# A T5-style attention beside hard-routed trees: the second normalisation taken from the first one's sums, and the bias table's split and the node biases moved within the head

### What does this kernel compute?

```
xn = (x - mean(x)) / sqrt(var(x) + 1e-5)
attention: softmax(q k^T * scale + bias[bucket(j - i)]) v, then w_proj, b_proj

trees:     mu = mean(xn); sd = std(xn, ddof=1)
           x2 = (xn - mu) / sqrt(sd + 1e-5)            # second normalisation
           node = 0
           8 times: node = 2*node + 1 + (x2 . nw[node] + nb[node] > 0)
           leaf = node - 255
           h = act(x2 . w1[leaf] + b1[leaf]);  result = h . w2[leaf] + b2[leaf]
           q, k, v = three trees (relu) of x2; y = x2 + softmax(q k^T / sqrt(128)) v
           result = y + fourth tree (gelu) of y
out = x + attention + trees
```

### Which lines change?

1. The sum of squares of the second normalisation is no longer measured. With s1 the sum of squares of x - mean, r the first factor and s2 the sum of the scaled row, it is s1 r r - s2 s2 / 128. ACT's second round of 16 squares goes. s2 comes from a DVE sum for tiles 0 to 7 and from the accumulator of ACT's scaling for tiles 8 to 15. There is no subtraction of the second mean: x2 = xn * f + (-mean * f), on ACT in one activation (Identity with scale and bias), on DVE in two operations.
2. `table_high` moves ahead of the end of the first sum of squares, `table_low` behind the copies to `xnT`. The table uses banks 6 and 7, and x2 is transposed into banks 4, 5, 0 and 1.
3. `nb_rows` is loaded earlier on SP, transposed right behind the table's matmuls, and negated on DVE behind `table_high`. The tiny matmuls for `pop` (`ancestors`) move behind the first logits, `pop` itself behind the first two comparisons.
4. POOL does `tree_rows` ahead of the rest of `far_rows`.

```diff
@@ sync
             sp.dma_start(tab_s, table).then_inc(S["d_f"], 16)
+            sp.dma_start(nb_rows, ...).then_inc(S["d_nb"], 16)
...
-            sp.dma_start(nb_rows, ...).then_inc(S["d_n"], 16)
@@ gpsimd
             tree_edges()
+            pool.wait_ge(S["d_far"], 32)
+            pool.wait_ge(S["d_f"], 48)
+            G.tensor_tensor(tab_s, tab_s, far[0:BUCKETS, 0, :], ALU.subtract).then_inc(S["tab_in"], 1)
+            tree_rows()
             far_rows()
-            tree_rows()
@@ vector
             dve.wait_ge(S["d_x"], 16)
-            norm(acc[:], 0, tok(t1))
-            V.tensor_scalar(st[:, 1, :], st[:, 1, :], 1.0 / P, EPS_LN, ALU.mult, ALU.add).then_inc(S["rt_in"], 1)
-            inverse_root(1, 1)
+            for half in halves:
+                then(V.tensor_reduce(st[:, 0, half], acc[:, half, :], X, ALU.add))
+                then(V.tensor_scalar(st[:, 0, half], st[:, 0, half], -1.0 / P, None, ALU.mult))
+                dve.sem_inc(S["ln_m"], 1)
+            V.tensor_tensor(tok(t1), acc[:], st[:, 0, :].unsqueeze(2).to_broadcast([P, NT, P]), ALU.add).then_inc(S["ln_sub"], 1)
+            table_high()
+            dve.wait_ge(S["nbt"], 1)
+            then(V.tensor_scalar(nbT[:]..., ps[:, 5, 0:2 * (NTREE + 1)], -1.0, None, ALU.mult))
+            dve.sem_inc(S["nbt"], 1)
+            dve.wait_ge(S["ln_sq"], 1)
+            V.tensor_scalar(st[:, 4, :], st[:, 1, :], 1.0 / P, EPS_LN, ALU.mult, ALU.add).then_inc(S["rt_in"], 1)
+            inverse_root(4, 1)
...
-            table_high()
+            then(V.tensor_tensor(st[:, 1, :], st[:, 1, :], st[:, 4, :], ALU.mult))
+            then(V.tensor_tensor(st[:, 1, :], st[:, 1, :], st[:, 4, :], ALU.mult))
+            dve.wait_ge(S["ln_out"], 1)
+            then(V.tensor_reduce(st[:, 2, halves[0]], tok(t1)[:, 0:HT], X, ALU.add))
             dve.wait_ge(S["ln_out"], 2)
-            norm(tok(t1), 2, tok(t3))
+            then(V.tensor_tensor(st[:, 3, :], st[:, 2, :], st[:, 2, :], ALU.mult))
+            then(V.scalar_tensor_tensor(st[:, 3, :], st[:, 3, :], -1.0 / P, st[:, 1, :], ALU.mult, ALU.add))
+            then(V.tensor_scalar(st[:, 3, :], st[:, 3, :], 1.0 / (P - 1), None, ALU.mult))
+            dve.sem_inc(S["rt_in"], 1)
+            then(V.tensor_scalar(st[:, 2, :], st[:, 2, :], -1.0 / P, None, ALU.mult))
...
+            then(V.tensor_tensor(st[:, 2, :], st[:, 2, :], st[:, 3, :], ALU.mult))
             dve.sem_inc(S["ln_r"], 1)
+            V.tensor_tensor(xr[:, 0:HT, 0:P], tok(t1)[:, 0:HT], wide(3, halves[0]), ALU.mult).then_inc(S["ln_sub"], 1)
             dve.wait_ge(S["ln_sub"], 2)
+            V.tensor_tensor(xr[:, 0:HT, 0:P], xr[:, 0:HT, 0:P], wide(2, halves[0]), ALU.add).then_inc(S["ln_out"], 1)
             for k in range(4):
                 dve.wait_ge(S["xT_ps"], k + 1)
                 V.tensor_copy(xnT[:, k * NS:(k + 1) * NS], bank(k)).then_inc(S["xnT_sb"], 1)
+            table_low()
@@ scalar (the second of the two rounds)
-                for i in range(NT): ... ACT.Square ... accum_out
+            for i in range(NT // 2, NT):
+                last = A.activation(tok(t1)[:, i], tok(t1)[:, i], ACT.Copy, scale=st[:, 4, i:i + 1], accum_out=st[:, 2, i:i + 1])
...
+                last = A.activation(xr[:, i, 0:P], tok(t1)[:, i], ACT.Identity, scale=st[:, 3, i:i + 1], bias=st[:, 2, i:i + 1])
```

More of the change, by code:

```diff
@@ L211, in build @@
         VB = (2, 3, 4, 5)
+        XB = (4, 5, 0, 1)
         PJ = (1, 0)
@@ L495, in _ @@
             HT = NT // 2
[L497 to L509, removed]
+            rev = ps[0:H, WB:WB + 2, :]
             two = lambda a: a.rearrange("p (a b) -> p a b", a=2)
@@ L665, in _ @@
                     bits_of(i)
+                if i == 0:
+                    dve.wait_ge(S["pop"], 1)
+                    V.tensor_scalar(pop[:], ps[:, PATH_BANKS[0], 0:2], -0.5, -3.0, ALU.mult, ALU.add).then_inc(S["pop"], 1)
                 t, c = divmod(i, CHUNKS)
@@ L972, in _, with transposes @@
             pe.wait_ge(S["d_c"], 32)
-            def transposes(src, b0, done):
-                for k in range(4):
-                    for i in range(4):
-                        last = T.transpose(quarter(b0 + k, i), src(4 * k + i), ident)
-                    last.then_inc(S[done], 1)
-            pe.wait_ge(S["ln_out"], 2)
-            transposes(lambda i: tok(t1)[:, i, :], 0, "xT_ps")
-            pe.wait_ge(S["tab_sb"], 3)
-            pe.wait_ge(S["ln_out"], 4)
-            transposes(lambda i: xr[:, i, 0:P], 4, "xT_ps")
+            n = 2 * (NTREE + 1)
+            pe.wait_ge(S["d_nb"], 16)
+            T.transpose(ps[:, 5, 0:n], nb_rows, cst[0:n, C_ID:C_ID + n]).then_inc(S["nbt"], 1)
+            def transposes(src, banks, halves):
+                for k, b_ in enumerate(banks):
+                    if k % 2 == 0:
+                        pe.wait_ge(S["ln_out"], halves)
+                    if halves == 4 and k >= 2:
+                        pe.wait_ge(S["xnT_sb"], k - 1)
+                    for i in range(4):
+                        last = T.transpose(quarter(b_, i), src(4 * k + i), ident)
+                    last.then_inc(S["xT_ps"], 1)
+            transposes(lambda i: tok(t1)[:, i, :], range(4), 2)
+            pe.wait_ge(S["nbt"], 2)
+            transposes(lambda i: xr[:, i, 0:P], XB, 4)
             nws = [nodes[:, t * NODES:(t + 1) * NODES] for t in range(NTREE)]
@@ L1000, in follow @@
                 pe.wait_ge(S["bit"], 2 * i + 2)
-                if i > 0:
+                if i == 0:
+                    pe.wait_ge(S["pop"], 2)
+                else:
                     pe.wait_ge(S["oh"], 2 * i)
@@ L1038, in _, with ancestors @@
             pe.wait_ge(S["xT_sb"], 4)
-            pe.wait_ge(S["d_n"], 32)
-            pe.wait_ge(S["tc"], 1)
-            for h in range(2):
-                for k in range(2):
-                    last = T.matmul(ps[:, PATH_BANKS[0], h:h + 1], paths[:, k, h * P:(h + 1) * P], cbt[:, 1, 0:1],
-                                    start=k == 0, stop=k == 1)
-            n = 2 * (NTREE + 1)
-            T.transpose(ps[:, PATH_BANKS[0], 2:2 + n], nb_rows, cst[0:n, C_ID:C_ID + n]).then_inc(S["pop"], 1)
-            pe.wait_ge(S["pop"], 2)
+            pe.wait_ge(S["d_n"], 16)
+            def ancestors():
+                pe.wait_ge(S["tc"], 1)
+                pe.wait_ge(S["tab_sb"], 3)
+                for h in range(2):
+                    for k in range(2):
+                        last = T.matmul(ps[:, PATH_BANKS[0], h:h + 1], paths[:, k, h * P:(h + 1) * P], cbt[:, 1, 0:1],
+                                        start=k == 0, stop=k == 1)
+                last.then_inc(S["pop"], 1)
             for i in range(NTREE * CHUNKS + 3):
```

59 lines of the change are left out of this document (26 added, 33 removed).

### Where does the old version spend its time?

The page is one execution under the profiler, slowest core; times in us unless marked ns, Lnnn a source line. Parts: engine busy times, 40 slices in busy tenths (PEclk is TensorE's granted clock), DMA queues, the critical chain, the costliest instruction groups (busy, mean ns, idle before and its releaser), DMA issues.

```text
span 668.3 us, 11751 instructions
## 1 busy us (share of the span) xinstructions
PE 581.6 (87%) x3641; PEld 408.9 (61%) x3641; DVE 414.0 (62%) x967; ACT 354.4 (53%) x762; POOL 274.7 (41%) x288
## 2 busy tenths in 40 slices
PE   2289868999999999999999999988698989988976
PEld 0144457777777777777775656755265667675643
DVE  3856657666666666576766665576867564756730
ACT  4633323655556565555655546423244877786533
POOL 7951776770357870760038300000077800000880
PEclk9889998999999999999999999998789999999988
DMA  7988756785668794886512200000033654542231
GB/s 224 266 170 206 259 144 170 214 218 157 184 192 217 177 210 129 185 193 166 151 41 36 37 0 1 1 1 0 1 111 69 116 135 127 144 122 69 31 49 47
DMA packets 108701, 83.05 MB, mean 124 GB/s; under 512 B 8680, under 2 KB 105840, under 8 KB 108640
## 3 DMA queue, kind: packets, MB, share of 16 engines
q1 hardware_dynamic: 93344, 69.68, 38.8%
q0 software_dynamic: 15104, 12.63, 10.3%
q10 hardware_dynamic: 192, 0.00, 0.0%
HBM read 57.91 MB, written 24.36 MB: 123 GB/s over the span
## 4 chain that ended last, share of the span: by engine, by line
PE 62%; DVE 8%; ACT 8%; issue 5%; SPq 1%; DMA 0%; DVEq 0%; ACTq 0%
PE ps L1095 8%; PE ps L1107 8%; PE ps L1097 8%; PE ps L1084 7%; PE ps L1171 6%; PE ps L1161 6%; PE ps L1070 3%; DVE ps L693 3%; PE ps L1214 2%; PE ps L1228 2%; ACT hr L884 2%; ACT L873 2%; PE ps L1155 2%; PE ps L1166 2%; ACT L884 2%
## 5 line engine op out<-in xcount | busy, mean ns | idle before, releaser
L693 DVE CUSTOM_DVE_ANT_0 ps<-ps,strip 128x512 f32<-128x512 f32 x256 | 177.5, 699 | 110.9 <-PE ps L1084 105.2
L873 ACT ACTIVATE pt<-ps 128x512 f32<-128x512 f32 x256 | 150.6, 600 | 99.0 <-PE ps L1097 96.5
L1095 PE MATMUL ps<-qs,km 128*128 128x512 f32 x256 | 128.4, 501 | 8.7 <-ACT pt L873 7.4
L1084 PE MATMUL ps<-km,qs 128*128 128x512 f32 x256 | 112.1, 442 | 10.9 <-DVE mx L693 7.0
L432 POOL DMA_INDIRECT yt<-ys,slot x48 | 74.5, 1552 | 80.7 <-DMA ys<-yl 66.7
L884 ACT ACTIVATE hr<-ps,wt 128x128 f32<-128x128 f32 x192 | 54.9, 368 | 66.7 <-PE ps L1161 66.6
L1097 PE MATMUL ps<-u_lo,rev_r 128*128 128x220 f32 (+1 forms) x256 | 75.3, 294 | 0.0
L1097 PE MATMUL ps<-u_hi,rev_r 128*128 128x220 f32 (+1 forms) x256 | 73.8, 288 | 0.0
L1095 PEld LDWEIGHTS ps<-qs,km 128*128 128x128 f32 x256 | 49.6, 194 | 34.9 <-ACT pt L873 21.4
L427 POOL DMA_INDIRECT xs<-xr,slot x64 | 62.5, 977 | 19.7 <-issue 18.3
L1107 PE MATMUL ps<-pt,v_aug 128*32 128x512 f32 x512 | 69.9, 619 | 0.7 <-ACT pt L873 0.7
(11 more groups left out here) (227 smaller groups left out, 898.0 us busy)
## 6 DMA issues: line engine op xcount, KB each, us to landing
wt<-in_wl SPq DMA_DIRECT2D x192, 128.5 KB, 2.3
xl<-xs SPq DMA_DIRECT2D x48, 258.0 KB, 3.6
ys<-yl SPq DMA_DIRECT2D x48, 256.0 KB
xs<-mx SPq DMA_DIRECT2D x2, 3096.0 KB, 21.6
strip<-bias_bf SPq DMA_DIRECT2D x1, 3584.0 KB, 37.1
u_hi<-bias_hi SPq DMA_DIRECT2D x1, 2496.0 KB, 15.7
u_lo<-bias_lo SPq DMA_DIRECT2D x1, 2496.0 KB, 28.1
xs<-xr,slot POOLq DMA_INDIRECT x64
```

Of the source, the lines that this page charges most:

```text
L693: V.tensor_tensor_reduce(out=bank(u % 2), in0=bank(u % 2), in1=strip[:, HG * g + j, b0:b0 + NS], scale=1.0, scalar=LOWEST, op0=ALU.add, op ...
L873: A.activation(pt[:, kt % 2, j, :], bank(2 + u % 2), ACT.Exp).then_inc(S["ex"], 1)
L1084: T.matmul(bank(u % 2), qs[:, par, qt * P:(qt + 1) * P], backward(km[:, par, j, :]), start=True, stop=True).then_inc(S["p1"], 1)
L1095: T.matmul(bank(2 + u % 2), km[:, par, j, kt * P:(kt + 1) * P], qs[:, par, :], start=True, stop=False)
```

### What were the times without the change?

| | us |
|---|---|
| median of 3 runs | 673.77 (671.25 to 674.90) |
| the profiled execution's own time | 670.35 |
| its span (first to last instruction) | 668.3 |
| PE busy / DVE / ACT / POOL | 581.6 / 414.0 / 354.4 / 274.7 |

### Did it help?

The kernel now needs 1.1% less time.

| | before | after |
|---|---|---|
| median of the runs, us | 674.02 (669.32 to 679.48, 12 runs) | 665.91 (663.63 to 670.89, 12 runs) |
| the profiled execution's own time | 670.35 | 666.01 |
| its span | 668.3 | 664.2 |

The ratio is 0.989, with a 95% interval of 0.9857 to 0.9923: 1.1% faster, 0.011 x 674 = 7.4 us. The forecast was 666.7, with 662.5 to 671 as its range. The two profiles are only 4.1 us apart in span, since the one of before was taken in a quick execution of its kernel (670.35 beside a median of 674.02) and the one of after in a middling one.

The account below looks back on a forecast made before the run. PE holds the chain, so the start of its main loop decides: first `follow` from 43.82 to 36.7, -7.1 us, other items priced at nothing. From the median, 673.77 - 7.1 = 666.7 us; range 662.5 to 671.

Parts of the forecast that it names:

- What bounds the kernel: Whole kernel: PE holds 62% of the chain; moving the first `follow`, 43.82 to 36.7, moves everything behind it, 7.1 us.
- rival 1: Main loop: head shorter, but the gain is given back on landings; gain 2.9 us, 670.9 us; chance 0.11.
- First normalisation, unchanged: Head up to 18.9: unchanged; the 0.3 us by which DVE is late are covered by ACT's table load.
- Between the outputs: Head, from ACT's first to second output: the second starts at 25.9 instead of 32.40, 6.5 us earlier.
- theory E: Not in the prediction, formed later: a DVE operation stands still beside POOL's wide addition and delays the trees' start.
- The activation with a bias: Head, second output on ACT: same 0.305 us a tile as without bias; dearest reading 0.7 us more.
- The clock: Head, PE's transposes and first logits: up to 1.0 us saved if it holds, up to 1.9 lost if late; neither counted.
- rival 2: Head: the clock and the biased activation both go the dear way; gain 4.5 us, 669.3 us; chance 0.10.
- POOL: POOL in the head: `tree_rows` moved, running from about 11 to 27; first scatter at 57; priced at nothing.
- The loads: Bias table's loads: split ends 4.2 us later, `strip` lands 78.9 to 83.1, needed at 87.0; covered by 4 to 8 us.
- rival 3: Lead-in: the wait on `d_u` takes over; `strip` lands at 96.6, L682 2.5 us later, 676.3 us; chance 0.03.
- Rival 4: Head: accumulating scaling or DVE's two-step output dearer by several us, losing the gain; within 0.02 left for slower and no change.

Follow-up runs that it names:

- norm_only: Kernel before with the new second normalisation alone; table, node biases, tiny matmuls and POOL's order as before: 670.0 us, ratio 0.993.
- warm: Changed kernel plus 16 transposes nobody reads, keeping PE busy between the two transpose groups: 665.18 us, ratio 0.9865.
- after2: Changed kernel unaltered, second profiled execution: 666.62 us, ratio 0.9883.
- before2: Kernel before unaltered, second profiled execution: 675.46 us.
- before3: Kernel before unaltered, third profiled execution: 674.45 us.
- pool_back: Changed kernel with POOL's order put back, `far_rows` ahead of `tree_rows`: 666.68 us, ratio 0.9876.
- after3: Changed kernel unaltered, third profiled execution: 665.78 us, ratio 0.9864.
- best: Changed kernel plus 16 transposes in the head and 24 in the lead-in, DVE doing nine tiles of x2 and ACT seven: 662.75 us, ratio 0.984.
- acc_early: Changed kernel with POOL's wide addition moved directly behind `tree_rows`, beside the second normalisation: 670.15 us, ratio 0.996.
- lead_only: Changed kernel plus 24 transposes nobody reads on PE in the lead-in, ahead of the first scores: 663.8 us, ratio 0.9837.

### Why the forecast held, step by step

**What bounds the kernel: right.** The head shifts all that follows. Between the two first profiles the first `follow` is 2.9 us earlier (3.3 counted from the first sum), the lead-in 3.15, the first attention result 3.85, the end 4.1. Nothing was given back: rival 1 is out.

**First normalisation, unchanged: right.** ACT's first output starts 10.71 behind the first sum, 10.66 before (18.91 - 8.25).

**Between the outputs: right in kind, 0.6 short.** The accumulating scaling takes 3.19 for 8 (19.33 to 22.52), forecast 3.13. ACT's second output starts 18.26 behind the first sum, forecast 17.65. About half of the 0.6 lies ahead of the root's input (4.05 behind ACT's first output, forecast 3.79) and half behind it (3.50, forecast 3.23). The small steps on DVE cost more than the 0.21 each: L541 took 0.64, so DVE and not ACT ended last there. POOL beside it:

```profile
19.75 1.39 POOL L401 TENSOR_TENSOR b_pT<-b_pT,ks 128x256 bf16<-128x256 bf16 x1
```

This operation takes 0.67 the next time (22.26). It began while DVE's L540 ran (19.38 to 20.61), and L541 ended with it, at 21.16. So theory E on a small scale fits the unaltered kernel too, in both directions; no run tested it there.

**The activation with a bias: the wrong end taken.** I took 2.44 for the eight; it took 3.19, the 0.75 more that the text kept as its dearest reading (0.7). The row of after shows it, and `norm_only` has the same 3.19. The Trainium skill ("ScalarE: Activation LUTs", section "What ACT_TABLE_LOAD costs") says that each per-partition pointer operand adds about 93 ns to an activation; 8 x 0.093 = 0.74, and the trace agrees. The rule was there to be used. The squares' pitch of 0.39, from which the text had its 0.7, doesn't show it: the accumulating scaling, with no bias, has the same pitch, so there the accumulated sum accounts for it. The size was right by luck. With the 0.6 above, the logits start 25.97 behind the first sum, forecast 24.70.

**The clock: the step that failed.** "I take neither" was wrong for two of three profiles. The clock fell early in 29 to 30, and the logits were reached before it came back. In after the first four took 3.75 instead of 1.95, 1.8 more (forecast for that case: up to 1.9), and the next four 2.54, 0.6 more. H came out at 32.26 instead of 28.45: 1.3 from the two terms above, 2.5 from the clock. `warm` removes that part and the half rate of the transposes, which the forecast had counted in, and shows H 28.15; after2, where the clock was back before the logits, 29.85. So rival 2, which had a chance of 0.10, is what two of the three profiles of the changed kernel do. Its gain of 4.5, less the 0.6 between the outputs and the 0.6 of the second four logits, is 3.3 us against the first profile of before, and that is what the two first profiles show.

**Why the median came out at 665.9 all the same.** The forecast took its shift from one favourable profile of before and laid it on a median 3.4 us higher. What makes executions of before slower than that profile was taken for noise. before2 and before3 show what it is in part: logits at half rate (5.51 and 5.40 for eight instead of 3.70), in before2 with the clock back too late and in before3 with a second fall, and DVE's stand beside POOL. So the changed kernel pays the clock where the forecast had it free, and the kernel before pays it as well. Averaged, the head gained 6.2 (forecast 7.1) and the stretch from the lead-in to the first result 1.0 (forecast 0): 59.4 before, 58.4 after. The number was right partly by luck: two errors lay against each other. The collision was seen in one of three profiles of before and in none of after, where the conversion ends 2.8 us ahead of POOL's addition (34.24 and 37.07; 1.4 in the first profile of before) and `pop` no longer stands ahead of the logits. That it is rarer there isn't settled by three profiles each.

**POOL: right.** `tree_rows` ran from 11.14 to 26.15 (forecast 11 to 27). The first scatter came at 60.92, not 57, since the trees moved 3.2 and not 7. `pool_back` prices the order at nothing that can be measured. In `pool_back` the tiny matmuls ran at 38.78, behind four logits at half rate and so past the 37.4 at which the forecast saw `paths` ready; that hides the order.

**The loads: covered, as forecast, but less so.** SP after, and its issues with the us from issue to landing:

```profile
34.93 0.42 SPq L256 DMA_DIRECT2D bias_bf<-attT  x1
...
43.87 13.89 SPq L261 DMA_DIRECT2D strip<-bias_bf  x1
```
```profile
strip<-bias_bf SPq DMA_DIRECT2D x1, 3584.0 KB, 39.6
```

The write landed 5.6 us behind its issue, at 40.5, where 38.5 was forecast, and `strip` landed at 43.87 + 39.6 = 83.5, against 78.9 by the forecast's own reading. The profiles don't lay this on the later split. In before2, where it was issued at 30.41, it landed later still, at 41.0, and `strip` at 82.4; in before3 and after3 it landed at 37.0 and 37.7. In all six profiles it lands about 2 us after the DMA traffic ahead of it has died away (in the first of before at 36 to 37, not at 38 to 39 as the forecast read it), and that moment differs from execution to execution. The Trainium skill ("DMA: Bandwidth & Descriptors", section on queues, rings and completion order) had both rules: ring order, by which the late writes cost nothing, and with that the six profiles agree; and the turns that queues take, by which the estimate was 82.5. That the trace of after is near 82.5 is in part luck, since 2.1 of the 4.6 us come from the issue. The transfer itself took 37.1, 37.9 and 36.0 us before and 39.6, 40.7 and 37.9 after, on average 2.4 longer where 3.6 was estimated; whether the scatters beside it are the cause, no run shows.

The need is at 90.99, released by ACT and not by the load, so rival 3 did not occur. But the slack went from 15.2 us before (78.9 to 94.14) to 7.5, in after2 to 3.4 (84.5 to 87.87), and in `best`, landing 41.3 behind 44.79 at 86.1 with its need at 88.49, to 2.4. The next microseconds taken from the head will meet it.

**Rival 4, that an operation is dearer by several us: out.** Both dear ones together cost under 1 us.

### What carries over to other kernels?

A sum of squares of a scaled, centred row follows from that of the row before, so a second normalisation needs a sum that an engine can accumulate while it scales; that took a whole pass off the path here. Count one profile as one execution: before laying a forecast shift on a median, find out what makes the median slower than the profile, for the change may remove it or pay it too. When a chain is shortened ahead of PE work, ask whether PE will now be reached at half clock, and whether idle PE work in the pause is worth its place; and keep wide POOL operations away from DVE's small ones on the critical path.

### What did the runs show of the hardware?

- **A DVE operation stood still for as long as POOL's wide addition ran:** 4.48 us beside 4.51 (a conversion, 0.28 otherwise), and 4.49 beside 4.49 (16 columns, 0.17 otherwise). `acc_early` brought it about on purpose. Comparisons that read PSUM kept their 0.75 inside the same addition (after, at 38.38).
- **The clock column is not always the rate.** In before2 it reads 1.00 from 40 to 46 while eight logits take 5.51 us. In `lead_only` it reads 1.00 while four logits take 3.75, as in after, where it shows 0.50. The durations of equal matmuls tell.
- **PE's clock fell in different pauses in different executions** (head, 77.7, the 3.3 us wait of the lead-in, behind a late store at 120), each time with some us at half rate behind it. This fits the spread of 10 us among the runs of the kernel before; how much of the spread it makes wasn't measured.
- **A bias operand on ACT cost 0.75 us for eight 128-wide activations, and an accumulated sum also 0.75** (3.19 each instead of 2.44).
